# Layer 2 of a graph network: the sums of the part that went by come directly behind the gates on TensorE

## The chip, the cores and the metric

The kernel runs on one core of a Trainium2 chip. The metric is the device time of one execution in microseconds (us), the median of three runs. Before the change it is 2381.64 us, between 2371.83 and 2390.2 us.

## The reference

A graph has N = 6250 nodes of 128 features and E = 100000 edges with a source, a target and a weight, ordered by target. Three layers of message passing are computed. Layers 0 and 1 are graph convolutions: each edge brings the source's row, times the edge's weight, to the target's sum. Layer 2 is the one the change touches:

```
edge_feat = concatenate([x[src], x[tgt]], axis=1)
h = relu(edge_feat @ W1 + b1)
w = sigmoid(h @ W2 + b2)[:, 0]
agg = segment_sum(w[:, None] * x[src], tgt, N)
out = layernorm(x + agg) * gamma + beta
```

So each edge has a gate w, a number between 0 and 1 that depends on its source and its target, and the sum at the target takes the source's row times that gate. The products x @ W1[:128] (plus b1) and x @ W1[128:] are made once for each node and stored, so that an edge's hidden row is the sum of one row of the source's table and one of the target's.

## The kernel before, in words

Edges are cut into tiles of 128. Layer 2 has two ways to treat a tile.

- **Gathered tiles** (588 in layer 2). GpSimd (POOL) fetches for each tile 128 source rows of 256 numbers from the table `rows3` into one of 14 slots of `msg` by an indirect DMA (L767). The first 128 numbers are the row to be summed, the other 128 its share of the hidden row. Four or three tiles in turn make a **part**, because 28 tiles are cut into 8 parts (`TILES_OF`); even parts have four tiles and odd parts three. There are 168 parts.
- **Dense tiles**. Edges of the later half of the targets' order are not gathered: all 49 node windows of `tables` lie in SBUF, and TensorE picks rows out of them by products with matrices of zeros and ones.

Everything is a software pipeline over the parts, written by `sweep`: in step p each engine does its own stages for part p or for an earlier part. TensorE has four stages in the order of one list:

- `gate_late(p)`, lines 1036 and 1041: the hidden rows of part p's tiles, in bank 6 or 7. It waits for the gathers of the part's tiles, for VectorE's matrix `turnedM` (L1846) and for the target rows `bwin`.
- `got_late(p)`, lines 1063 and 1066, the **dense products**: two windows of dense rows and of their hidden rows.
- `scattered_late(p - 2)`, line 1080, the **scattered products**: two windows of dense rows, weighted by ScalarE, are added up at their targets in bank 4.
- `summed_late(p - 1)`, line 1026, the **sums**: for each tile of the part before, `msg` times `hot`, into bank 0 or 1. Each matmul raises `done`.

VectorE in its step p has `ones_late` (every third step two comparisons, L1861 and L1864, in the next step one, L1871), then `scored_late(p - 2)` (L1882 for the gathered tiles, L1890 for the dense windows, which waits for `got_late(p - 2)`), then `turns_late(p)` (L1846, which waits for the list `linesM` that SyncE fetches from `places`, and L1849, which builds `hot`), then `adds_late(p - 4)` (L1901), which adds a finished bank of sums to `S`. Every fourth of these adds has a load of register values ahead of it. ScalarE takes each part's gates (L1285) and multiplies `hot` by them (L1289), then the same for the dense windows (L1297, L1306).

The sums of a part have two waits. One is for ScalarE's product with the gates:

```
wait(pe, lane.added, d * TRIO + (sums_before + p - 2 + ADDED0 + 1))
pe.wait_ge(lane.gated, d * TRIO + (p + 1))
```

The first line is the other: the bank is one of two, so the add of two parts earlier must be done. GpSimd's gathers wait in turn for `done`, in pairs of tiles:

```
ahead = RING if layer < 2 else 2
if j % ahead == 0:
    pool.wait_ge(lane.done, i * UNIT + (before + j + ahead - 1 + DONE0 - SLOTS + 1))
```

With 14 slots, gather j and gather j + 1 may go once the sum of tile j + 1 - 14 is done. Seven is odd, so some pairs lie across two parts: the gather of the last tile of such a part waits for the sum of the first tile of the part three earlier. Each queue is served in order, so what stands ahead of a wait is done first, and what stands behind it waits too.

Of the kernel before, what the change touches and what calls it, by code (L numbers as in the profile page):

```python
# [46 lines left out]
PAIRS = 14  # L47
# [10 lines left out]
LOW = 7  # L58
# [5 lines left out]
TRIO = UNITS * PARTS  # L64
# [21 lines left out]
def gnn_kernel(nc, x, src, dst, weight, g_w1, g_b1, g_w2, g_b2,  # L86
# [6 lines left out]
    with ctx:  # L93
# [297 lines left out]
        def sweep(engine, steps, stages, block=UNIT):  # L391

            peeled = max(lag for lag, _ in stages) // block + 1

            def place(i, j):
                for lag, do in stages:
                    before = (lag - j + block - 1) // block if lag > j else 0
                    if not isinstance(i, int) or 0 <= i * block + j - lag < steps:
                        do(i - before if before else i, j - lag + before * block)

            for n in range(peeled * block):
                place(n // block, n % block)
            with engine.Fori(peeled, steps // block) as i:
                for j in range(block):
                    place(i, j)
            for n in range(steps // block * block, steps + max(lag for lag, _ in stages)):
                place(n // block, n % block)
# [389 lines left out]
        def _(pe):  # L797
# [107 lines left out]
            def products(layer, lane):  # L905
# [71 lines left out]
                def ranks_of(banks, last):  # L977
                    def ranks(i, c):
                        if c:
                            return  # L980
                        if last:
                            pe.wait_ge(s_chain, i * CHAIN + 2)
                        else:
                            pe.wait_ge(s_member, i + 1)
                            wait(pe, s_copied, i)
                            wait(pe, s_rowed, i)
                        for k in banks:
                            at = bank_tiles(k)
                            into = by_tile(bank[6 + k % 2][:, 0:BANK_TILES[k] * WINDOWS])
                            pe.matmul(into, minus[:, :], by_tile(memberT)[:, at, :], start=True, stop=False)  # L990
                            done = pe.matmul(into, onesB[:, :],  # L991
                                             through.rearrange("p (w t) -> p t w", t=PER)[:, at, :],
                                             start=False, stop=True)
                        if last:
                            done = pe.matmul(bank[6][:, 400:400 + 2 * WINDOWS], onesB[:, :],
                                             through.rearrange("p (n t) -> p n t", t=HALF)[:, :, HALF - 1],
                                             start=True, stop=True)
                        done.then_inc(s_rank, 1)
                    return ranks

                def sorts(half):
                    def sort(i, c):
                        if c:
                            return
                        pe.wait_ge(s_put, i * 2 + (half + 1))
                        for t in range(HALF):
                            last = pe.matmul(  # L1007
                                bank[7][half * PLACE:(half + 1) * PLACE, 0:RECS * WINDOWS],
                                placeOf[:, t, :], entry[:, t, :, :].rearrange("p r w -> p (r w)"),
                                start=(t == 0), stop=(t == HALF - 1))  # L1010
                        last.then_inc(s_sorted, 1)
                    return sort
# [68 lines left out]
                                      start=(w == 0), stop=(w == WINDOWS - 1)).then_inc(s_scat, 1)  # L1081

                if lane is main and layer == 2:
                    sweep(pe, TRIO * (PAIRS - LOW), [(0, gate_late), (0, got_late), (2, scattered_late),
                                                     (1, summed_late)], TRIO)
                elif lane is main and layer < 2:
                    if layer == 0:
                        pe.wait_ge(s_const, 20)
                        pe.wait_ge(s_scaled, GROUPS)
                    else:  # L1090
                        pe.wait_ge(s_rows, WINDOWS)
                    binned = [(8, turned), (2, ranks_of((2,), True)), (4, sorts(0)), (6, sorts(1))] * (layer == 0)
                    sweep(pe, PARTS * PAIRS, [(lag, got)] + binned + [(0, tiles), (lag + 1, scattered)]
                          + [(0, ranks_of((0, 1), False))] * (layer == 0), PARTS)
                elif layer < 2:
                    sweep(pe, count, [(0, summed)])
                else:
                    sweep(pe, count, [(TURN_LAG, turn), (GATE_LAG, gate_input), (SUM_LAG, gated_sum)])
# [11 lines left out]
            for layer in range(3):  # L1110
                if layer == 2:
                    pe.wait_ge(s_aread, WINDOWS)
                    pe.wait_ge(s_bread, WINDOWS)
                products(layer, main)
                if layer == 0:
                    pe.wait_ge(s_known, 1)
# [4 lines left out]
                with pe.If(extras > 0):  # L1121

                    pe.wait_ge(main.added, ADDED0 + main.sums_before[layer] + main.sums[layer])
                    pe.wait_ge(s_fold, (2 * PAIRS, 4 * PAIRS, 5 * PAIRS - LOW)[layer])
                    if layer == 0:
                        pe.wait_ge(s_rowed, PAIRS + ROWED)
                    products(layer, other)
# [927 lines left out]
```

## Time and profile before

| | |
|---|---|
| median of the runs | 2381.64 us (2371.83 to 2390.2) |
| the profiled execution | 2374.11 us, its span 2372.3 us |
| mean granted TensorE clock | 0.93 of full speed |
| TensorE matmuls busy | 1968.3 us (83%) |
| VectorE busy | 1608.7 us (68%) |
| GpSimd busy | 1484.8 us (63%) |
| ScalarE busy | 987.2 us (42%) |

Busy time is the sum of the records of an engine; loads of registers and waits are not in it. The profile gives for each group of instructions the idle time of the engine just ahead of it, and what ended that idle time ("releaser"; "issue" where nothing that the profile shows had to come first). A chain of waits follows the end of the program back to what released each step. The layer in question lies between 1501 us and 2321 us of the span.

### The profile page before, as it was taken

To read this page: it belongs to the slowest core of one execution; us is meant where nothing else is said; L and a number is where in the kernel's file an instruction comes from. 1 tells how busy PE (TensorE), PEld (TensorE's weight loads), DVE (VectorE), ACT (ScalarE), POOL (GpSimd) and SP (SyncE) were. 2 spreads that over 40 slices of the span, in tenths; PEclk is the share of its full clock that TensorE was granted. 3 is DMA by queue.
4 is the path that set the end of the run, shared out by engine and by line. 5 is a ranking of instruction groups with operands and counts; after the bars stand their busy time and mean duration, and the time that the engine had idled before them with its cause. 6 is when DMAs were issued, how large, how long until landed. Compare 5 with 4: busy or idle time off the path is not lost.

```text
span 2372.3 us, 62360 instructions
## 1 busy us (share of the span) xinstructions
PE 1968.3 (83%) x16750; PEld 1714.0 (72%) x16750; DVE 1608.7 (68%) x4840; ACT 987.2 (42%) x3370; POOL 1484.8 (63%) x1420
## 2 busy tenths in 40 slices
PE   3445899999899978999899887589998899889895
PEld 2223788788788868888788776477777778777775
DVE  5996776776777665565555557567676677667676
ACT  0302444445454443333333326344444444444444
POOL 0407767677677407777777740767677777777770
PEclk9685999999999989999999988799999999999998
DMA  3011322222232233333333323656666666666651
GB/s 93 0 51 48 84 76 76 80 76 76 74 81 76 65 88 93 99 92 95 93 89 97 90 57 117 168 161 167 163 167 173 167 169 165 161 165 167 172 153 58
DMA packets 233601, 257.57 MB, mean 109 GB/s; under 512 B 65120, under 2 KB 200552, under 8 KB 233448
## 3 DMA queue, kind: packets, MB, share of 16 engines
q0 software_dynamic: 53312, 128.54, 20.6%
q1 hardware_dynamic: 180136, 127.44, 19.8%
q14 instruction: 112, 0.92, 0.1%
q8 instruction: 41, 0.67, 0.1%
HBM read 235.29 MB, written 19.84 MB: 108 GB/s over the span
## 4 chain that ended last, share of the span: by engine, by line
PE 39%; issue 16%; POOL 15%; DMA 13%; DVE 10%; DVEq 4%; SPq 1%; ACT 1%; POOLq 0%; ACTq 0%
POOL msg L767 14%; DMA msg<-rows,picked 12%; PE bank L961 6%; PE bank L972 6%; PE bank L1063 4%; PE bank L1036 4%; PE bank L1041 3%; PE bank L952 3%; PE bank L1007 3%; PE bank L1026 3%; PE bank L1066 2%; PE bank L1080 2%; DVEq L1690 2%; DVE raw L1775 2%; PE bank L991 1%
## 5 line engine op out<-in xcount | busy, mean ns | idle before, releaser
L767 POOL DMA_INDIRECT msg<-rows,picked x1372 | 1436.3, 1047 | 604.9 <-issue 375.4
L1198 ACT ACTIVATE kept<-bank,weightS 128x128 f32<-128x128 f32 x1372 | 382.1, 373 | 646.5 <-PE bank L961 595.8
L961 PE MATMUL bank<-tables 128*128 128x128 f32 x2744 | 382.3, 292 | 17.2 <-issue 9.3
L961 PEld LDWEIGHTS bank<-tables 128*128 128x128 f32 x2744 | 342.9, 201 | 52.1 <-issue 18.4
L972 PE MATMUL bank<-tables,kept 64*128 64x128 f32 x5488 | 366.7, 281 | 14.1 <-DVE S L1753 12.7
L972 PEld LDWEIGHTS bank<-tables,kept 64*128 64x128 f32 x5488 | 324.3, 188 | 42.8 <-ACT kept L1198 18.9
L952 PE MATMUL bank<-hot,msg 128*128 128x128 f32 x1568 | 257.8, 294 | 86.5 <-DMA msg<-rows,picked 44.6
L952 PEld LDWEIGHTS bank<-hot,msg 128*128 128x128 f32 x1568 | 212.5, 198 | 126.2 <-issue 87.5
L1739 DVE TENSOR_TENSOR tables<-iota,localS 128x768 f32<-128x768 f32 x224 | 217.5, 971 | 57.3 <-PE bank L972 56.9
L1036 PE MATMUL bank<-msg,ident 128*128 128x512 f32 (+1 forms) x336 | 164.5, 572 | 99.2 <-DMA msg<-rows,picked 98.9
L1733 DVE TENSOR_SCALAR tables<-lines,partIndex 128x768 f32<-128x768 bf16 x224 | 143.6, 641 | 148.0 <-DMA lines<-lists 122.4
L1285 ACT ACTIVATE gateM<-scoreM,ab 128x4 f32<-128x4 f32 (+1 forms) x168 | 49.9, 297 | 424.0 <-DVE bank L1882 421.9
L1063 PE MATMUL bank<-tables,raw 128*128 128x256 f32 x686 | 211.5, 391 | 1.8 <-ACT kept L1306 1.6
L1882 DVE SCALAR_TENSOR_TENSOR bank<-bank,vec 128x128 f32<-128x128 f32 x588 | 153.7, 319 | 87.0 <-PE bank L1041 86.6
L1289 ACT ACTIVATE hot<-hot,gateM 128x128 f32<-128x128 f32 x588 | 190.1, 390 | 5.4
L1026 PE MATMUL bank<-hot,msg 128*128 128x128 f32 x1176 | 159.3, 276 | 2.4 <-DVE S L1901 2.4
L1205 ACT ACTIVATE msg<-msg,wT 128x128 f32<-128x128 f32 x392 | 131.9, 422 | 61.9 <-DMA msg<-rows,picked 42.0
L1066 PEld LDWEIGHTS bank<-bwin,raw 128*128 128x128 f32 x686 | 133.6, 195 | 19.0
L1026 PEld LDWEIGHTS bank<-hot,msg 128*128 128x128 f32 x1176 | 144.8, 192 | 3.1 <-DVE S L1901 3.0
L1066 PE MATMUL bank<-bwin,raw 128*128 128x128 f32 x686 | 134.0, 278 | 0.0
L1036 PEld LDWEIGHTS bank<-msg,ident 128*128 128x128 f32 x336 | 51.3, 193 | 109.9 <-issue 109.5
L1890 DVE SCALAR_TENSOR_TENSOR bank<-bank,vec 128x128 f32<-128x128 f32 x343 | 95.1, 319 | 42.9 <-PE bank L1066 42.2
(276 smaller groups left out, 2821.3 us busy)
## 6 DMA issues: line engine op xcount, KB each, us to landing
lines<-lists SPq DMA_DIRECT2D x245, 192.0 KB
msg<-rows,picked POOLq DMA_INDIRECT x1372
bwin<-brows SPq DMA_DIRECT2D x224, 64.0 KB
rows<-tables SPq DMA_DIRECT2D x28, 448.0 KB, 3.1
kept<-places SPq DMA_DIRECT2D x84, 128.0 KB
wT<-lists SPq DMA_DIRECT2D x49, 192.0 KB
kept<-places SPq DMA_DIRECT2D x84, 96.0 KB
lines<-lists SPq DMA_DIRECT2D x35, 224.0 KB
```

Of the source, the lines that this page charges most:

```text
L767: pool.indirect_dma_start(out=msg[:, slot, 0:width], out_offset=None, in_=table[:, :], in_offset=bass.IndirectOffsetOnAxis(ap=picked[:, n, ...
L952: pe.matmul(bank[c % 2][:, 0:P], msg[:, j % SLOTS, 0:H], hot[:, j % SLOTS, :], start=(j == TILES_OF[c][0]), stop=(j == TILES_OF[c][-1])).t ...
L961: pe.matmul(got_bank(n, k), oneT(c % BUFS)[:, at:at + P], T[:, w, :], start=True, stop=True).then_inc(s_got, 1)
L972: last = pe.matmul(bank[4 + half][:, 0:P], kept[at, w % KEPT, :], hotP(c % BUFS)[at, k * P:(k + 1) * P], start=(w == 0), stop=(w == WINDOW ...
L1026: pe.matmul(bank[p % 2][:, 0:P], msg[:, j % SLOTS, 0:H], hot[:, j % SLOTS, :], start=(j == tiles[0]), stop=(j == tiles[-1])).then_inc(lane ...
L1036: pe.matmul(bank[6 + p % 2][:, 0:n * P].rearrange("p (t f) -> p t f", f=P), ident[:, :], msg[:, first:first + n, H:2 * H], start=True, sto ...
L1063: pe.matmul(into[:, 2 * k * P:2 * (k + 1) * P].rearrange("p (a f) -> p a f", f=H), late(c % BUFS)[:, at:at + P], tables[:, :, w, :], start ...
L1066: last = pe.matmul(into[:, (2 * k + 1) * P:2 * (k + 1) * P], late(4 + c % BUFS)[:, at:at + P], bwin[:, 4 + c % BUFS, :], start=False, stop ...
L1198: act.activation(kept[:, w % KEPT, :], got_bank(n, k), ACT.Copy, scale=weightS[:, ds(i * WINDOWS + w, 1)]).then_inc(s_evac, 1)
L1289: last = act.activation(hot[:, j % SLOTS, :], hot[:, j % SLOTS, :], ACT.Copy, scale=gateM[:, p % 2, k:k + 1])
L1739: dve.tensor_tensor(hotP(c % BUFS)[:, 0:size * P].rearrange("p (w f) -> p w f", f=P), iota[:, :].unsqueeze(1).to_broadcast([P, size, P]), ...
L1882: last = dve.scalar_tensor_tensor(z, z, 0.0, vec[:, 3, :], ALU.max, ALU.mult, accum_out=scoreM[:, p % 2, k:k + 1])
```

## The change

In the list that sets the order of TensorE's four stages in layer 2, `summed_late` moves from the last place to the second. Its lag stays 1: in step p it is still the part p - 1 that is summed.

```diff
@@ -1081,8 +1081,8 @@
                 if lane is main and layer == 2:
-                    sweep(pe, TRIO * (PAIRS - LOW), [(0, gate_late), (0, got_late), (2, scattered_late),
-                                                     (1, summed_late)], TRIO)
+                    sweep(pe, TRIO * (PAIRS - LOW), [(0, gate_late), (1, summed_late), (0, got_late),
+                                                     (2, scattered_late)], TRIO)
```

Nothing is added or removed, and the queues of the four other engines stay as they are. On TensorE, in two steps in a row of the running pipeline (L1036 and L1041 are the gates, L1026 the sums, L1063 and L1066 the dense, L1080 the scattered products), before:

```order
L1036 MATMUL bank<-msg,ident 128x384
L1041 MATMUL bank<-bwin,recs 128x128 x3
L1063 MATMUL bank<-tables,raw 128x256
L1066 MATMUL bank<-bwin,raw 128x128
L1063 MATMUL bank<-tables,raw 128x256
L1066 MATMUL bank<-bwin,raw 128x128
L1080 MATMUL bank<-raw,kept 128x128 x2
L1026 MATMUL bank<-hot,msg 128x128 x4
L1036 MATMUL bank<-msg,ident 128x512
```

At the same place with the change:

```order
L1036 MATMUL bank<-msg,ident 128x384
L1041 MATMUL bank<-bwin,recs 128x128 x3
L1026 MATMUL bank<-hot,msg 128x128 x4
L1063 MATMUL bank<-tables,raw 128x256
L1066 MATMUL bank<-bwin,raw 128x128
L1063 MATMUL bank<-tables,raw 128x256
L1066 MATMUL bank<-bwin,raw 128x128
L1080 MATMUL bank<-raw,kept 128x128 x2
L1036 MATMUL bank<-msg,ident 128x512
```

The sums have gone past the dense and the scattered products of their step; the next part's gates now stand behind the scattered products. In the second step of the layer, where no scattered product is due yet, the piece of the difference is:

```order
-L1063 MATMUL bank<-tables,raw 128x256
-L1066 MATMUL bank<-bwin,raw 128x128
-L1063 MATMUL bank<-tables,raw 128x256
-L1066 MATMUL bank<-bwin,raw 128x128
-L1026 MATMUL bank<-hot,msg 128x128 x4
+L1026 MATMUL bank<-hot,msg 128x128 x4
+L1063 MATMUL bank<-tables,raw 128x256
+L1066 MATMUL bank<-bwin,raw 128x128
+L1063 MATMUL bank<-tables,raw 128x256
+L1066 MATMUL bank<-bwin,raw 128x128
```

There too the sums have only passed the dense products.

## Rows read from the trace of the kernel before

**Rows 1.** Page, chain that ended last: shares of the span by line.
```profile
POOL msg L767 14%; DMA msg<-rows,picked 12%; PE bank L961 6%; PE bank L972 6%; PE bank L1063 4%; PE bank L1036 4%; PE bank L1041 3%; PE bank L952 3%; PE bank L1007 3%; PE bank L1026 3%; PE bank L1066 2%; PE bank L1080 2%; DVEq L1690 2%; DVE raw L1775 2%; PE bank L991 1%
```

**Rows 2.** Busy time by stretch: engines (instructions), then TensorE clock, DMA share, GB/s.
```profile
1700.00:1800.00 100.00, 91.94 (x605) 79.84 (x605) 70.49 (x319) 47.83 (x160) 69.99 (x73) 0.98 0.62 167
```

**Rows 3.** Waits, 1501 to 2313 us: waiter <- releaser: total, times, longest.
```profile
POOL msg L767 <- issue: 141.8, 456, 1.8
...
PE bank L1036 <- DMA msg<-rows,picked: 98.9, 59, 21.8
...
POOL msg L767 <- PE bank L1026: 83.8, 131, 3.4
DVE raw L1846 <- DMA kept<-places: 50.3, 25, 3.8
...
DVE placeAt L1846 <- DMA kept<-places: 21.0, 8, 5.1
DVE S L1901 <- issue: 19.0, 31, 1.0
DVE recs L1846 <- DMA kept<-places: 14.3, 16, 1.6
```

**Rows 4.** GpSimd's gathers, same stretch: busy us, mean ns | idle before.
```profile
L767 POOL DMA_INDIRECT msg<-rows,picked x588 | 585.1, 995 | 225.8 <-issue 141.8 <-PE bank L1026 83.8
```

**Rows 5.** TensorE in order of time, two steps: start, us, what, [idle before].
```profile
1764.02 1.10 PE L1036 MATMUL bank<-msg,ident 128*128 128x512 f32 x2 [1.25 <-DMA msg<-rows,picked]
...
1765.84 0.60 PE L1063 MATMUL bank<-tables,raw 128*128 128x256 f32 x2
...
1767.60 0.83 PE L1026 MATMUL bank<-hot,msg 128*128 128x128 f32 x6
1768.27 0.81 PE L1036 MATMUL bank<-msg,ident 128*128 128x384 f32 x2
...
1771.34 1.06 PE L1026 MATMUL bank<-hot,msg 128*128 128x128 f32 x8
1772.23 1.02 PE L1036 MATMUL bank<-msg,ident 128*128 128x512 f32 x2
```

**Rows 6.** Chain of waits around one late gather: start, us, what.
```profile
1806.06 0.68 PE bank L1026 x6
...
1807.07 4.45 DMA msg<-rows,picked
...
1811.65 1.10 PE bank L1036 x2
```

**Rows 7.** GpSimd in order of time: first, longest and last long pause.
```profile
1520.76 0.94 POOL L767 DMA_INDIRECT msg<-rows,picked  x1 [0.92 <-PE bank L1026]
...
1596.50 0.95 POOL L767 DMA_INDIRECT msg<-rows,picked  x1 [3.40 <-PE bank L1026]
...
2289.29 0.94 POOL L767 DMA_INDIRECT msg<-rows,picked  x1 [0.73 <-PE bank L1026]
```

**Rows 8.** VectorE in order of time, around the adds.
```profile
1777.62 0.29 DVE L1901 TENSOR_TENSOR S<-S,bank 128x128 f32 x1 [0.57 <-issue]
...
1807.11 0.28 DVE L1901 TENSOR_TENSOR S<-S,bank 128x128 f32 x1
...
1811.31 0.66 DVE L1846 TENSOR_SCALAR raw<-kept,partIndex 128x384 f32<-128x384 bf16 x1 [1.32 <-DMA kept<-places]
```

**Rows 9.** TensorE beside them: the dense products' end, the next gates.
```profile
1805.22 0.39 PE L1066 MATMUL bank<-bwin,raw 128*128 128x128 f32 x2
...
1807.21 0.83 PE L1041 MATMUL bank<-bwin,placeAt 128*128 128x128 f32 x6
1807.88 0.60 PE L1063 MATMUL bank<-tables,raw 128*128 128x256 f32 x2
```

**Rows 10.** ScalarE, the gates of the same part.
```profile
1805.80 1.28 ACT L1289 ACTIVATE hot<-hot,gateM 128x128 f32<-128x128 f32 x4
```

**Rows 11.** TensorE, the gates behind a long wait.
```profile
1782.82 2.04 PE L1036 MATMUL bank<-msg,ident 128*128 128x512 f32 x2 [2.28 <-DMA msg<-rows,picked]
```

## The prediction

> **What bounds the kernel now.** I read four views in this order. First the page's chain that ended last [rows 1]: its largest lines are GpSimd's gathers (14%) and their DMAs' way into `msg` (12%), which in layer 2 alternate with TensorE's lines. Second, the stretches of layer 2 [rows 2]: TensorE's matmuls take 92 of 100 us at a granted clock of 0.98, GpSimd's gathers 70, VectorE 70, ScalarE 48. That looks like a TensorE bound, and it is misleading, because each gather also has some 0.30 us of issue that is not counted as busy. Third, the gathers as a group [rows 4]: 588 of them, 585.1 us busy, 225.8 us idle before them, 810.9 us in all. An ordinary gap is 0.30 us (141.8 us over 456 gaps that nothing visible ended is 0.31 each [rows 3]). So GpSimd going without a pause would need 585.1 + 587 x 0.30 = 761 us. It loses 225.8 - 176.1 = **49.7 us**, nearly all where the releaser is L1026, the sums: 83.8 us in 131 gaps [rows 3], 44.5 above 0.30 each. The pauses are few and long: I count 47 gaps over 0.5 us, 46.4 us above 0.30 each, of which the first, the longest (3.40 us) and the last are in [rows 7]. Fourth, the chain around a late gather [rows 6]: sums of a three-tile part at 1806.06, one gather whose DMA takes 4.45 us, then at once the gates of a later part at 1811.65. TensorE in turn has 98.9 us of waits for gathered rows ahead of the gates, in 59 places; 21.8 of it is the first fill [rows 3].
>
> So layer 2 is a ring: sum, slot free, gather, DMA, gates, sum. GpSimd sets the pace at 7 gathers for two steps, 7 x 1.295 = 9.07 us by the mean (1.25 by a short one gives 8.75), and TensorE without a stall does two steps in 1772.23 - 1764.02 = 8.21 us [rows 5]. It is close, and the pauses come where the ring's delay shows.
>
> **The change part by part.**
>
> *The sums come earlier.* Between the gates' end and the sums stand the dense and scattered products: 1767.60 - 1765.84 = 1.76 us [rows 5]. With the change `done` rises by that much earlier in its step, less what the sums now wait themselves. A released gather that was paused goes earlier by as much. If each of the 47 pauses is shortened by 1.76 us and none below the ordinary gap, 3.7 us of the 46.4 stay, by the list of pauses. If the sums wait 0.66 us (below) and the shortening is 1.1, 10.6 us stay. I take 1.4 us, between the two, since half of the steps have no such wait: 6.5 stay, **-40 us**. More than 49.7 us isn't to be had as long as there are 588 gathers at this length.
>
> *The sums' own waits.* They have two, and the work that hid them now stands behind them. ScalarE's product with the gates: in the rows it ends at 1805.80 + 1.28 = 1807.08 [rows 10], the next gates of TensorE at 1807.88 [rows 9], 0.80 us later. The moved sums don't change the work between one part's gates and its own sums by more than the 1.76 us, and this 0.80 is already measured at the new place, behind the next gates: no wait. The add of two parts earlier is tighter. VectorE does it behind L1890, which waits for the dense products, and these now come later by one part's sums: 1768.27 - 1767.60 = 0.67 us with three tiles, 1772.23 - 1771.34 = 0.89 with four [rows 5]. In the rows the dense products end at 1805.22 + 0.39 = 1805.61 [rows 9], the add at 1807.11 + 0.28 = 1807.39 [rows 8], 0.49 us ahead of the gates' end at 1807.88. With 0.67 more it is 0.18 late. Where values are loaded ahead of the add it takes 0.5 to 0.6 us more (31 times, 19.0 us [rows 3]; one of 0.57 in [rows 8]), and the sums wait some 0.7 us. Those are the odd steps; in even steps TensorE mostly stands at a gather ahead of the gates, and the add is long done. Two steps have 9.07 - 8.21 = 0.86 us of room under GpSimd's pace, so 0.18 or 0.7 once in two steps costs nothing while that cover holds. What doesn't fit are late lists: `turnedM` (L1846) stands ahead of the add on VectorE and waits for its list 25 + 8 + 16 = 49 times, 85.6 us, 1.75 each, at most 5.1 [rows 3]. In [rows 8] 1.32 of such a wait passed while TensorE had to wait for its gather until 1811.65 anyway [rows 6]. Bounds: 0 if all of it passes so, and 49 x (1.75 - 0.86) = 44 us if each stands ahead of a sum. I take 7 us, near the lower end, because the one seen in full was covered: one in seven, 1 us each. **+7 us**.
>
> *The dense and scattered products come later* by 0.67 or 0.89 us. Behind the dense ones stand VectorE's L1890 and ScalarE's L1306; the weighted rows are wanted only two steps on, and the next use of the bank is three steps on. Cost 0; if that cover were gone, it would show as waits of L1063 for L1306.
>
> *Queues that it passes.* The moved step issues matmuls only. On GpSimd the gathers wait for its `done` in the order as before, and SyncE waits for `z`, `hotT` and landed gathers, all of which come no later than now. The last sums end 1 us earlier and the last scattered products as much later, once: 0.
>
> Sum: -40 + 7 = **-33 us** against the profiled 2374.11, so 2341. The median of the runs lies 7.5 us above the profiled execution, by which it would be 2349. I put the forecast between the two, at **2345 us**.
>
> **The rivals.** What a measurement can tell from no change here is about 1%, 24 us.
>
> 1. *GpSimd's full pace* (chance 0.12). All pauses go; the gain is 42 to 49.7 us, 2374 - 49.7 = 2324. For it: after a pause taken away the next one has also more room. Against it: the pauses of 3 us come with late DMAs, which the order doesn't change.
> 2. *The ring only moves its delay* (0.27). GpSimd's 9.07 and TensorE's 8.21 + 0.4 are so close that an unevenness in either stops both. The 0.86 of room is eaten by the add waits and the late lists (0.7 + 1.75 in a bad pair), and of the gain 0 to 24 us stay: 2358 to 2382, counted from the median. For it: TensorE is 92% busy.
> 3. *The late lists stand ahead of the sums* (0.11), the case on the other side. TensorE is served in order: while the sums wait for VectorE's add, the dense products, which need nothing from it, wait too, and L1890 with them, and the next add. If the 49 list waits are paid at 1.75 us each, 85.6 us, against the 40 gained, the time is 2374 + 46 = 2420; at 49 x 1.0 it is 2383. It decides where a list comes later than the room of 0.86 us and the sum is not held back by a gather anyway; more than 40 us of such waits in all turn the sign.
> 4. *The clock falls at the new waits* (0.05). Behind an idle 2.28 us at the gates the first product took 2.04 us [rows 11] and not 1.10 [rows 5], as at the lower of its two levels (1.2 for 2.4 GHz). If short waits at the sums did the same once in each 24 steps on top of today's, 7 x 2 us, and the stops at the gates stayed, it would take 14 us and with rival 2 bring the time back to no change, some 2374. The rows speak against it: behind 1.25 us of idle the product took 1.10 us [rows 5]. The Trainium skill's page "TensorE: Matmul & The Clock Gate", section "Part 1: The HAM clock gate (the "warmup" mystery)", has TensorE throttled by default and released by activity, so that waits put in are a danger and waits taken out a help; this trace agrees in its one long stop, and no row shows what several short ones do.
>
> That the change doesn't do what it says is out: the sums stand behind the gates in every step of the new order.
>
> **How the numbers follow.** The forecast, a gain of 24 to 42 us, has 0.45: 2332 (2374 - 42) to 2358 (the median less 24). With rival 1 that makes 0.57 for faster by over 1%; rivals 2 and 4 are within 1%, 0.32; rival 3 is 0.11, slower. The range goes from the full pace, 2324 less 2 for the spread of runs, to the end of rival 2, 2382 and 2 more: 2322 to 2384.
>
> **What would show it.** Right: GpSimd's idle before L767 falls from 225.8 to some 190 us, and the pauses with releaser L1026 that are over 1 us nearly vanish. TensorE's waits for gathered rows ahead of L1036 fall by half, and new waits of L1026 with releaser L1901 appear in the odd steps, 20 to 50 us in all. The time from the first to the last gather falls from 811 to some 775 us, and all before 1501 us stays. Wrong: L1026 waits over 60 us in total for L1901, with VectorE's waits for `kept<-places` ahead of them; or GpSimd's pauses stay though the sums come earlier, which would mean that the landing of the gathers sets them.

## The result and the profile after

The changed kernel takes 2362.94 us (median of 6 runs, 2353.75 to 2367.06), the kernel before 2379.09 us (6 runs). The ratio is 0.9925, with a 95% interval of 0.9901 to 0.9949: about 0.75% faster, 18 us of the ratio and 16 of the medians. Forecast were 2345 us and a gain of 33. The time lies in the stated range, which also held no change at all; the gain is half of the forecast, under the 1% for which I gave 0.57.

The profiled execution took 2367.06 us, 7 less than that of before. Its first gather of layer 2 came 3 us later than before (1505.13 for 1501.81 us), which the change can't cause, so layer 2 itself is better read from the gathers. This is their group after the change, to be set beside [rows 4]:

```profile
L767 POOL DMA_INDIRECT msg<-rows,picked x588 | 589.8, 1003 | 209.5 <-issue 150.0 <-PE bank L1026 59.5
```

Busy and idle together went from 810.9 to 799.3 us. Idle above 0.30 us a gap went from 49.7 to 33.4 us, 16 less where I had forecast 33 less. The busy part rose by 4.7 us, 8 ns a gather.

The waits in the changed layer (waiter <- releaser: total, times, longest), to be set beside [rows 3]:

```profile
DVE bank L1890 <- PE bank L1066: 162.5, 157, 2.8
POOL msg L767 <- issue: 150.0, 484, 1.6
...
POOL msg L767 <- PE bank L1026: 59.5, 104, 3.3
PE bank L1026 <- DVE S L1901: 48.7, 56, 2.9
...
PE bank L1036 <- DMA msg<-rows,picked: 36.9, 22, 20.8
...
DVE S L1901 <- issue: 19.3, 32, 1.1
DVE placeAt L1846 <- DMA kept<-places: 12.6, 7, 3.3
```

TensorE hardly waits at the gates any more: 36.9 - 20.8 (the first fill) = 16 us for 77 before. It now waits 48.7 us at the sums. Together that is 65 for 77 us: the waiting changed its place more than it went away. VectorE's waits for `kept<-places`, 85.6 us before, are down to 18.6, since it now waits for the dense products ahead of them: 162.5 us, for 41.5 before, in this row of the kernel before:

```profile
DVE bank L1890 <- PE bank L1066: 41.5, 108, 1.4
```

GpSimd's pauses over 0.5 us, added up gap by gap in the profiled execution of each kernel, tell more by the sums that the gather's pair waits for. The sums of three-tile parts stand in even steps, those of four-tile parts in odd steps. Each number is us above 0.30 a gap. Three of the pauses in either row (0.3 to 1.5 us each) have no sum as their releaser; they are counted with their pair.

| | pauses for sums of even steps | of odd steps | number of pauses |
|---|---|---|---|
| before | 35.7 | 10.8 | 47 |
| changed | 6.7 | 23.4 | 23 |

At the even steps the change did what the sum said. At the odd ones the pauses more than doubled. Two of them, from GpSimd in order of time:

```profile
1719.41 0.95 POOL L767 DMA_INDIRECT msg<-rows,picked  x1 [2.90 <-PE bank L1026]
...
1738.66 0.95 POOL L767 DMA_INDIRECT msg<-rows,picked  x1 [1.95 <-PE bank L1026]
```

What lies ahead of the first is seen on VectorE and TensorE some 7 us earlier:

```profile
1711.45 0.42 DVE L1846 TENSOR_SCALAR placeAt<-kept,partIndex 128x384 f32<-128x384 bf16 x1 [2.24 <-DMA kept<-places]
1711.79 0.60 DVE L1849 TENSOR_TENSOR hot<-iota,localM 128x384 f32<-128x384 f32 x1
1712.31 0.28 DVE L1901 TENSOR_TENSOR S<-S,bank 128x128 f32 x1
...
1712.64 0.94 PE L1026 MATMUL bank<-hot,msg 128*128 128x128 f32 x6 [1.88 <-DVE S L1901]
1713.41 0.38 PE L1063 MATMUL bank<-tables,raw 128*128 128x256 f32 x1
...
1718.15 1.15 PE L1026 MATMUL bank<-hot,msg 128*128 128x128 f32 x8
```

A list came late, the add stood behind it, the sums (of a three-tile part, in an even step) behind the add, and the dense products, which needed nothing of all that, behind the sums. So the next step, with the sums at 1718.15 that the paused gather waits for, came late as a whole.

SyncE issues these lists, and between two blocks of 24 parts it jumps back to the start of its loop. These are its issues there; the last is the late list, for part 19 of its block:

```profile
1697.34 0.34 SPq L633 DMA_DIRECT2D bwin<-brows  x1
1703.05 0.52 SPq L548 DMA_DIRECT2D picked<-srcT  x1
1706.39 0.36 SPq L619 DMA_DIRECT2D bwin<-brows  x1
1707.02 0.82 SPq L622 DMA_DIRECT2D kept<-places  x1
```

The view shows no branches or loads of registers; the trace has them. The jump (L403) ends at 1697.86 and the next instruction starts at 1702.63, 4.8 us later; the five jumps of this layer are followed by 4.4 to 5.8 us of nothing. From 1703.57 to 1706.39, another 2.8 us, SyncE loads and checks five row numbers (L615). Of the 18.6 us that VectorE still waits for such lists, 11.9 are for part 19, in six of seven blocks (the first of the six, 2.1 us, comes before any jump back). VectorE has such an end of its own, once per block: from its jump to the next instruction in its queue pass 3.1 to 4.1 us, and its first operation of the new block shows most of that as idle time:

```profile
1850.36 0.82 DVE L1861 TENSOR_SCALAR raw<-lines,partIndex 128x768 f32<-128x768 bf16 x1 [2.98 <-issue]
...
1963.36 0.62 DVE L1861 TENSOR_SCALAR raw<-lines,partIndex 128x768 f32<-128x768 bf16 x1 [3.47 <-issue]
...
1854.50 1.13 PE L1026 MATMUL bank<-hot,msg 128*128 128x128 f32 x8 [1.40 <-DVE S L1901]
```

The third row is TensorE behind the first: the sums of the step wait 1.40 us. The kernel before has the same stops (one of 3.08 us "issue" at L1861 at 2085 us); no term of my sum holds them.

### The profile page after: what moved, and what is told of

Read it like the earlier page. It is cut to its first block, busy times and chain, and to the rows that moved or that the text cites. A ratio compares the mean times of both kernels' runs of the same rounds, so it can differ in the third digit from the quotient of the medians.

```text
span 2365.3 us, 62360 instructions
## 1 busy us (share of the span) xinstructions
PE 1975.7 (84%) x16750; PEld 1712.4 (72%) x16750; DVE 1606.1 (68%) x4840; ACT 996.3 (42%) x3370; POOL 1493.6 (63%) x1420
## 4 chain that ended last, share of the span: by engine, by line
PE 37%; issue 18%; POOL 16%; DVE 13%; DMA 8%; DVEq 5%; SPq 2%; ACT 1%; POOLq 0%; ACTq 0%
POOL msg L767 16%; PE bank L961 7%; PE bank L972 7%; DMA msg<-rows,picked 6%; PE bank L1026 4%; PE bank L1063 3%; PE bank L952 3%; PE bank L1007 3%; DVEq L1690 2%; PE bank L1036 2%; PE bank L1066 2%; PE bank L1041 2%; DVE raw L1775 2%; PE bank L991 1%; DMA kept<-places 1%
## 5 line engine op out<-in xcount | busy, mean ns | idle before, releaser
L952 PE MATMUL bank<-hot,msg 128*128 128x128 f32 x1568 | 259.8, 294 | 88.4 <-DMA msg<-rows,picked 42.8
L1026 PE MATMUL bank<-hot,msg 128*128 128x128 f32 x1176 | 169.0, 284 | 52.0 <-DVE S L1901 48.7
L1063 PE MATMUL bank<-tables,raw 128*128 128x256 f32 x686 | 209.3, 387 | 0.0
L1890 DVE SCALAR_TENSOR_TENSOR bank<-bank,vec 128x128 f32<-128x128 f32 x343 | 94.5, 316 | 162.9 <-PE bank L1066 162.5
L1026 PEld LDWEIGHTS bank<-hot,msg 128*128 128x128 f32 x1176 | 145.3, 192 | 68.8 <-DVE S L1901 68.8
L1036 PE MATMUL bank<-msg,ident 128*128 128x512 f32 (+1 forms) x336 | 159.1, 556 | 37.2 <-DMA msg<-rows,picked 36.9
L1066 PEld LDWEIGHTS bank<-bwin,raw 128*128 128x128 f32 x686 | 133.1, 194 | 18.8
L1066 PE MATMUL bank<-bwin,raw 128*128 128x128 f32 x686 | 134.4, 278 | 0.0
L1726 DVE TENSOR_TENSOR S<-S,bank 128x128 f32 x224 | 63.0, 281 | 86.6 <-issue 79.4
```

The lines of the kernel that those rows point to most:

```text
L952: pe.matmul(bank[c % 2][:, 0:P], msg[:, j % SLOTS, 0:H], hot[:, j % SLOTS, :], start=(j == TILES_OF[c][0]), stop=(j == TILES_OF[c][-1])).t ...
L1026: pe.matmul(bank[p % 2][:, 0:P], msg[:, j % SLOTS, 0:H], hot[:, j % SLOTS, :], start=(j == tiles[0]), stop=(j == tiles[-1])).then_inc(lane ...
L1036: pe.matmul(bank[6 + p % 2][:, 0:n * P].rearrange("p (t f) -> p t f", f=P), ident[:, :], msg[:, first:first + n, H:2 * H], start=True, sto ...
L1063: pe.matmul(into[:, 2 * k * P:2 * (k + 1) * P].rearrange("p (a f) -> p a f", f=H), late(c % BUFS)[:, at:at + P], tables[:, :, w, :], start ...
L1066: last = pe.matmul(into[:, (2 * k + 1) * P:2 * (k + 1) * P], late(4 + c % BUFS)[:, at:at + P], bwin[:, 4 + c % BUFS, :], start=False, stop ...
```

## The experiments

Twelve kernels ran in three groups, each with its own runs of the kernel before. The ratios are to these, in brackets the 95% intervals; differences between kernels of about 0.2% are not told apart. In the pause table further down are the counts of one profiled execution each.

**Is it the wait for the add?** VectorE's add goes ahead of its scores:

```diff
-(0, ones_late), (2, scored_late), (0, turns_late), (4, adds_late)
+(0, ones_late), (4, adds_late), (2, scored_late), (0, turns_late)
```

On the changed kernel:

> The changed kernel, with VectorE's add of a finished bank (adds_late, loads of values and all) moved ahead of its scores and one-hot matrices in the same step, so that it no longer stands behind the wait for the dense products. Theory A (the moved sums wait for the add, 48.7 us in 56 waits of the changed trace, and these waits feed back into GpSimd's pauses): the waits of L1026 for L1901 fall below 10 us, GpSimd's pauses above the ordinary gap fall from 33 to some 20 us, and the time is 10 to 20 us under the changed kernel, some 2345 us. Theory B (TensorE only waits there instead of at the gates, and the landing of the gathers sets the time either way): the waits of L1026 go too, but return as waits of L1036 for gathered rows, and the time stays within 5 us of 2363.

Measured: 0.9953 (0.9930 to 0.9976), 2363.88 us, no better than the changed kernel. Its waits:

```profile
PE bank L1036 <- DMA msg<-rows,picked: 66.5, 37, 20.9
POOL msg L767 <- PE bank L1026: 65.7, 98, 3.5
...
PE bank L1026 <- ACT hot L1289: 31.9, 15, 3.4
```

The waits of TensorE for L1901 are down to 1.4 us, and the time stayed. The gates wait 46 us again (66.5 without the first fill), and where the add had been late, ScalarE's product with the gates now is: 15 waits, nine of them, 1.7 to 3.4 us each and 25 us together, in steps 19 and 23 of the block; in the changed kernel the long waits for the add are in steps 18 and 23. So theory A falls. The ordinary waits for the add, 0.2 to 1.1 us, cost nothing that shows, as theory B had it; that the few long events cost is what the later runs bear out.

On the kernel before:

> The kernel before, with the same move of VectorE's add and nothing else. Both theories: in the old order no sum waits for an add (2.4 us in all), so the time stays within 5 us of the kernel before. If it gains 10 us or more, VectorE's order is worth something by itself and the reading of adds_first has to be taken against this one.

Measured: 0.9995 (0.9967 to 1.0023). VectorE's order is worth nothing by itself there.

**Only the loads of values go ahead of the wait for the dense products**, in the changed kernel:

```diff
+(4, loads_late), (2, scored_late), (0, turns_late), (4, adds_late)
```

> The changed kernel, with only the loads of values (every fourth add) moved ahead of VectorE's wait for the dense products; the adds stay. Theory A: of the waits at the sums four fifths are in the steps behind such a load (43 of 54 us, 0.5 us longer each), so the waits fall by about 42 x 0.5 = 21 us, and the time by 5 to 10 us against the changed kernel. Theory C (late lists ahead of the add are what counts, not the loads): the waits and the time stay within 3 us.

Measured: 0.9952 (0.9928 to 0.9977), 2361.99 us. The waits at the sums fell from 48.7 to 30.5 us (7.4 for the add, 23.1 for ScalarE's product), and there was no gain, so this size of wait is covered.

**The load is done twice**, a dose of VectorE's time right ahead of every fourth add, in the changed order and in the old one:

```diff
                     if p % 4 == 0:
                         load_bases(baseP, d * TRIO + p, range(p, p + 4))
+                        load_bases(baseP, d * TRIO + p, range(p, p + 4))
```

> The changed kernel, with each load of four values ahead of an add done twice, 42 times 0.5 to 0.6 us more on VectorE. Theory A: every one of these falls on a wait of the sums, 21 to 25 us more of waits, and the time rises by 8 to 20 us to about 2378. Theory B: no change beyond 4 us, as TensorE's waits are only moved from the gates.

> The kernel before, with each load of four values ahead of an add done twice (42 loads more, which cost 1.3 us each in the run on the changed kernel, 55 us, where the time rose by 79). Theory A' (in the changed order whatever holds the add up reaches TensorE at once; in the old order the dense and scattered products, 1.76 us, cover it): the time rises by less than 25 us. Rival D (VectorE's chain is on the path in either order): it rises by 60 to 80 us as there.

Measured: changed order 1.0288 (1.0246 to 1.0329), 2442.46 us, **79 us** over the changed kernel; old order 1.0033 (1.0011 to 1.0056), 2381.28 us, 6 over its kernel before. In the changed order I had expected 8 to 20 us. The dose was the same in both, but larger than expected, 80.2 and 82.4 us ahead of the add for 19:

```profile
POOL msg L767 <- PE bank L1026: 138.6, 123, 4.2
...
PE bank L1026 <- DVE S L1902: 101.6, 49, 3.9
...
DVE S L1902 <- issue: 80.2, 42, 2.6
```

And with the old order:

```profile
POOL msg L767 <- PE bank L1026: 94.3, 130, 4.2
...
DVE S L1902 <- issue: 82.4, 42, 2.6
```

This is the clearest pair of all. Some 60 us more of hold-up ahead of the adds (1.9 us each where there was 0.5) is all but hidden in the old order, and in the new one it is paid in full: the profiled execution rose by 67 us, the median by 79. The 1.76 us of dense and scattered products that the sums have passed were the cover. Theory A', stated after the first group, holds here.

**Half of the change.** The sums move in one kind of step only:

```diff
-[(0, gate_late), (0, got_late), (2, scattered_late), (1, summed_late)]
+[(0, gate_late), (1, summed_odd), (0, got_late), (2, scattered_late), (1, summed_even)]
```

`summed_odd` does something for odd parts alone, which are summed in even steps.

> The kernel before, with the sums moved directly behind the gates in the even steps only (those of the three-tile parts); in the odd steps they stay last. Theory A': GpSimd's pauses at the pairs that wait for an even step's sums (24.9 of 46 us before, tiles 10 and 24 of 28) go as in the changed kernel, and the sums of the odd steps, behind which all ordinary waits for the add lie (53.7 of 65 us), wait for nothing; the time is 15 to 30 us under the kernel before, at or under the changed kernel. Rival E (the late events at parts 18, 19 and 23 of 24 and the landing of the gathers set the time): no more than the changed kernel gains, 12 to 16 us, since these events stay.

> The kernel before, with the sums moved behind the gates in the odd steps only (those of the four-tile parts), the complement of even_early, which left the time (2373, with pauses of 5.1 us at the even steps and 31.4 at the odd ones, before 35.6 and 9.3). Theory F (a pause at one kind of step moves to the other, and only both moved at once take it away): the pauses at the even steps stay at 30 us or more, and the time is within 6 us of the kernel before. Rival A'' (the odd half carries the gain): it gains 10 us or more by itself.

Measured: even steps alone 0.9987 (0.9965 to 1.0009), odd steps alone 0.9996 (0.9976 to 1.0016). I had expected 15 to 30 us of the first and was wrong; the second did as theory F says. The gathers' groups, even first:

```profile
L767 POOL DMA_INDIRECT msg<-rows,picked x588 | 593.4, 1009 | 221.3 <-issue 148.3 <-PE bank L1026 72.9
```

```profile
L767 POOL DMA_INDIRECT msg<-rows,picked x588 | 592.6, 1008 | 222.0 <-issue 145.2 <-PE bank L1026 76.8
```

| kernel | pauses, even steps | odd steps | first to last gather, us |
|---|---|---|---|
| before | 35.7 | 10.8 | 810.7 |
| even steps early | 5.1 | 36.9 | 814.6 |
| odd steps early | 42.1 | 0.7 | 814.4 |
| changed (both) | 6.7 | 23.4 | 799.2 |
| both, adds first | 14.6 | 22.5 | 807.0 |
| both, queues straight | 1.9 | 4.6 | 779.6 |
| old order, queues straight | 28.0 | 17.4 | 803.9 |

The two rows with straight queues belong to the next experiment. A pause taken away at one kind of step comes back at the other. I read this as a ring that is late as a whole, with the pause only where it is seen; whether the halves would still gain nothing with the loop ends gone was not run.

**The loop ends go.** Layer 2 of VectorE and SyncE is written out straight over its seven blocks:

```diff
-            peeled = max(lag for lag, _ in stages) // block + 1
+            peeled = steps // block if straight else max(lag for lag, _ in stages) // block + 1
...
-            with engine.Fori(peeled, steps // block) as i:
+            if not straight:
+                with engine.Fori(peeled, steps // block) as i:
```

> The changed kernel, with layer 2 of VectorE and SyncE written out straight over all seven blocks, without a loop. At each end of the loop VectorE is idle 2.3 to 4.2 us ahead of L1861 for no reason that the profile shows, six times, and SyncE's list for part 19 of each block comes late. Theory E: these 12 or so events of 2 to 3 us are what is left of the pauses; without them the time falls by 15 to 25 us to about 2342. Theory B (gather pace): it falls by less than 6 us.

> The kernel before, with the same two queues written out straight. Theory E: here 1.76 us of dense and scattered products cover a good half of each event, so it gains less than the changed kernel, 5 to 12 us. If it gains as much as there, the events are no part of what the new order lost.

Measured: on the changed order 0.9875 (0.9841 to 0.9909), **2343.11 us**; on the old order 0.9987 (0.9965 to 1.0009), 2372.43. With the changed order:

```profile
L768 POOL DMA_INDIRECT msg<-rows,picked x588 | 594.1, 1010 | 185.7 <-issue 152.0 <-PE bank L1027 33.7
```

Idle above the ordinary gap is 185.7 - 176.1 = 9.6 us: GpSimd goes nearly without a pause. The same edit gives 20 us by the medians (0.5% by the ratios) in the new order and 3 us in the old, where I had expected 5 to 12. Theory E holds in the new order, and theory B, by which the landing of the gathers sets the time, falls. Read the other way round, the change of order is worth 29 us once both queues are straight (2372.43 to 2343.11). Together the two edits give 32 us, alone 16 and 3. That the sum is more than its parts is plain in the gathers of the profiled executions (31.1 us together, 11.5 and 6.8 alone); by the ratios the surplus is 0.4%, about the size of the intervals.

The straight edit takes away the jumps and keeps the loads of row numbers: SyncE's 2.8 us of them are still 2.6.

**Which of the two queues**, each straight by itself in the changed kernel:

> The changed kernel, with only VectorE's queue of layer 2 written out straight; SyncE keeps its loop. Both queues straight gave 2343 us, 20 under the changed kernel's 2363. Theory E1 (VectorE's six stops of 2.3 to 4.2 us at its loop's end carry most of it): 12 to 20 us under the changed kernel, 2343 to 2351. Theory E2 (SyncE's late list for part 19 of each block carries it): 0 to 6 us under it.

> The changed kernel, with only SyncE's queue of layer 2 written out straight; VectorE keeps its loop. Theory E1: 0 to 8 us under the changed kernel. Theory E2: 12 to 20 us under it. If the two single ones together gain as much as both at once, the events cost what they last, each by itself; if less, a pair of them has to go before the gathers go free.

Measured: VectorE alone 0.9896 (0.9878 to 0.9914), SyncE alone 0.9897 (0.9879 to 0.9914), 2352.66 and 2354.66 us. For VectorE alone theory E1 had 12 to 20 us and E2 0 to 6; 10 fits neither. By the medians each gives about half of the 20, and in the profiles the pauses are 12.3 and 17.1 us for 30.0 with both loops and 6.5 with none. The intervals of 0.9875 and 0.9896 overlap, so that the second adds to the first is likely by the pauses but not shown by the times. In the kernel with SyncE straight VectorE's stop is still there and its wait for the list of part 19 has gone from 11.9 to 1.4 us:

```profile
1846.97 0.77 DVE L1862 TENSOR_SCALAR raw<-lines,partIndex 128x768 f32<-128x768 bf16 x1 [3.05 <-issue]
```

Without the jump SyncE stands at the same place of the block and waits for gathers to land, before the issue at 1706.12 for example, so not all of its stop was lost time; how much of it was, no view shows:

```profile
1700.14 0.37 SPq L634 DMA_DIRECT2D bwin<-brows  x1
1706.12 0.50 SPq L549 DMA_DIRECT2D picked<-srcT  x1
```

**Straight queues and adds first:**

> The changed kernel with both queues straight and VectorE's adds ahead of its scores. With the stops gone, GpSimd's pauses are down to 8.7 us, so there is hardly anything left for the add waits (26 us at the sums) to cost. Theory B' (ordinary add waits of 0.2 to 0.9 us fit in TensorE's room under GpSimd's pace): within 4 us of 2343. Theory A: 10 us or more under it.

Measured: 0.9889 (0.9871 to 0.9907), 2353.94 us, 11 over the 2343 where theory B' had within 4, though the ratios' intervals overlap. The gathers were 600.5 us busy there, the most of all kernels. Nothing beyond the straight queues was gained, so theory A falls here too.

## Why the prediction was right or wrong

- **What bounds layer 2: right.** GpSimd's pauses are what there is to gain; the kernel that lost almost all of them gained most, and the start of layer 2 lay between 1498 and 1509 us in all kernels, in no order that goes with their gains.
- **The sums come earlier, -40 us: the mechanism right, the term mis-sized.** I shortened each pause by 1.4 us by itself. At the even steps this held, 35.7 to 6.7. But the pauses hang together, as the two half changes show: at the odd steps 10.8 became 23.4. The measured fall is 16 us (49.7 to 33.4). With both queues straight the same change takes 39 us of them away (from 48.2 to 9.6), about the 40 of the term, so what it lacked were the loop ends.
- **The sums' own waits, +7 us: the size of the ordinary one right, what counts wrong.** The odd steps' waits came about as worked out, 0.2 us without a load ahead of the add and mostly 0.7 with one (1.1 in one part of each block), and TensorE's 48.7 us of waits for the add are within the 20 to 50 I had named. That they fit in TensorE's room was right too (adds first, loads first: no gain). I put the risk on late lists of 1.75 us each in any step, and most of those went, 85.6 to 18.6 us. What I had not in the sum are the two stops in each block of 24 parts, the loop ends of VectorE and SyncE, which reach the sums as waits of up to 2.9 us. Before, TensorE's 1.76 us of dense and scattered products lay between them and the sums. **This is the step that failed:** +7 us for the cover given away was worked out from the ordinary step and one late list, not from the worst step of the block. The straight queues give back 20 us by the medians and 12 by the ratios, 3 of which the old order gives too.
- **GpSimd's pace held fixed: nearly.** A gather took 995 ns before, 1003 in the changed kernel and 1010 with straight queues: 4.7 and 9.0 us more over 588 gathers. Between the two kernels with straight queues it rose from 986 to 1010 ns, 14.4 us, so that of the 39 us of pauses 24 are left in the gathers' stretch (803.9 to 779.6). It does not simply follow the pauses, as the half changes had 1009 and 1008 ns with their pauses nearly unchanged. What lengthens it was not tried.
- **Dense and scattered products later: right** at cost 0. No wait of L1063 for L1306 of any size appears. VectorE waits more at L1890 (162.5 for 41.5 us) and less at the lists behind it.
- **The rivals.** The result is rival 2: of the gain 0 to 24 us stay. Its reason, unevenness that stops both, fits, though what counts is the loop ends, one of which makes a list late, and not the ordinary loads and lists that it names. Rival 3, whose chain (add late, sums wait, dense products wait behind them) is real, is what the doubled load made, +79 us; the kernel's own lists are not late enough. Rival 1 was nearly reached in the pauses once the loop ends were gone (9.6 of 49.7 us left), but not in the time, 32 us for its 42 to 49.7, as the gathers themselves took 9.0 us more. Rival 4: the mean granted clock is 0.931 for 0.93, no loss.
- **The signs.** Waits of L1026 for L1901 (48.7 us) came as forecast, and the waits at the gates fell by more than the half that I had named. GpSimd's idle time fell to 209.5 us and not to 190, the gathers' stretch to 799 us and not to 775, and of 24 pauses over 1 us with releaser L1026 14 stayed.
- **What was luck.** The range held the result because rival 2 was in it. That rival has the rows and the outcome right, but the loop ends that make the unevenness are in none of its terms.

## What to carry to other kernels

Work that stands between a wait and its releaser is cover, and here its worth was set by the latest events of the loop, not by the ordinary step: look at each engine's longest idle time, at the loop's end above all, before moving such work away. When two engines in a ring are close in pace, pauses can't be counted off one by one: here those taken away at one kind of step came back at the other. The move that shortens the ring and the removal of rare stops gave 32 us together and 16 and 3 apart (the surplus is plain in one profile of each kernel, less so in the times), so a move that disappoints is to be tried again once the rare stops are gone.

## What the runs showed of the hardware

A jump back to the start of the loop was followed by 3.1 to 4.1 us without an instruction on VectorE and by 4.4 to 5.8 us on SyncE in the changed kernel, and by 0.19 us on ScalarE and 0.11 us on GpSimd, whose jumps span fewer instructions: 686 and 386 from jump to jump in the trace, 282 and 61 on the other two. With the code straight the stops are gone. The Trainium skill's page "Runtime: NRT & Kernel Launch", section "Instruction fetch mechanics", says that a taken branch to a place outside the two pages at hand makes the engine fetch the target first. The stops fit that: they follow the jumps, and the profile counts fewer packets in the DMA queue that brings instructions with every loop taken out, 112 with both loops, 95 with SyncE straight, 99 with VectorE straight, 82 with both. The first of these, in the changed kernel, and the last:

```profile
q14 instruction: 112, 0.92, 0.1%
```

```profile
q14 instruction: 82, 0.67, 0.1%
```

Within SyncE's stop from 1697.86 to 1702.63 us four such packets start, of 8192 bytes each. That the stops last as long as the fetch is not shown.

A load of four values ahead of an add held VectorE up by 0.6 us (19.3 us over 32 times); a second one directly behind it added 61 us over 42 times, 1.4 to 1.5 us each.
